# Two node stages of a graph kernel placed ahead of its convolutions, with the second one's norm made inside the two logits stages

### What does this kernel compute?

```python
loops = arange(n); s, d = concat([src, loops]), concat([dst, loops])
def gatv2_conv(x, Wl, Wr, att, bias):
    xl, xr = (x @ Wl).reshape(n, H, D), (x @ Wr).reshape(n, H, D)      # H = 4 heads, D = 128
    e = einsum('ehd,hd->eh', leaky_relu(xl[s] + xr[d], 0.2), att)
    alpha = softmax of e over the edges of each destination
    return segment_sum(alpha[:, :, None] * xl[s], d).mean(axis=1) + bias
h  = relu(layernorm(x))                                               # layer_norm below: with gain and shift
h1 = relu(layer_norm(gatv2_conv(h, ...1), g1, be1) + h)
h2 = layer_norm(gatv2_conv(h1, ...2), g2, be2) + h1
x  = x + h2
h3 = relu(layernorm(x))                                               # the input of the third layer
```

### Which lines change?

Both node stages run first, one after the other, and then the two convolutions' logits, softmax and aggregate. The second node stage now only projects, normalizes, adds the two inputs and writes the sum to X2: one GpSimd pass and one store a tile, with the sum on VectorE and the copy of the transposed tile on ScalarE. The last layernorm and the constant row of its 98 tiles are made in the logits stages, 49 tiles in each, one beside each edge tile: a load of X2, statistics on VectorE, square root and application on ScalarE, the row on VectorE in the first stage and on GpSimd in the second, two stores (H3 and a new table X3). Rings in the logits stages are shorter (gathered rows from 7 to 5 and 6, sloped from 4 to 3, logits from 3 to 2 in the first). The node stages make the mean weight themselves. In the aggregates GpSimd waits for a tile's weighing before its own work on it, and positions found in the first node stage are kept aside until the first aggregate's end.

```diff
-    each = 64 if spread else 128
+    each, R, X, L, Q, S = 64 if spread else 128, 6 if spread else 5, 5, 3 if spread else 2, 2, 3
+    node = lambda d: layer * N + d
...
-            hdx, hdx_out = m.sbs("hdx", [P, SUB, 2, D]), m.sems("hdx_out")
-        sloped, leaky = m.sbs("sloped", [P, TILE], n=H), m.sbs("leaky", [P, TILE], n=2 * H)
-        logit = [m.sbs(f"logit{j}_", [P, TILE], n=3) for j in range(2)]
+            hdx, hdx_out = m.sbs("hdx", [P, SUB, 2, D], n=R), m.sems("hdx_out", R)
+        sloped, leaky = m.sbs("sloped", [P, TILE], n=S), m.sbs("leaky", [P, TILE], n=2 * H)
+        logit = [m.sbs(f"logit{j}_", [P, TILE], n=L) for j in range(2)]
+        x2, h3, eps = m.sbs("x2", [P, SUB, D], n=X), m.sbs("h3", [P, SUB, D], n=Q), m.sb("eps", [P, 1])
+        norm = Norm(m, "norm", ring=X)
+        x2_in, x3_out, h3_out, h3_made, x3_made = m.sems("x2_in", X), m.sems("x3_out", X), m.sems("h3_out", Q), m.sem("h3_made"), m.sem("x3_made")
         hsT_ps, hdT_ps = m.ps("hsT_ps", [P, TILE]), m.ps("hdT_ps", [P, TILE])
...
+                def load_x2(d):
+                    past(sp, x3_out[d % X], 16 * (d // X))
+                    sp.dma_start(x2[d % X][:, :, :], node_rows(g.X2, node(d))).then_inc(x2_in[d % X], 16)
+
+                def store_node(d):
+                    sp.wait_ge(h3_made, d + 1)
+                    sp.dma_start(node_rows(g.H3, node(d)), h3[d % Q][:, :, :]).then_inc(h3_out[d % Q], 16)
+                    sp.wait_ge(x3_made, d + 1)
+                    sp.dma_start(node_rows(g.X3, node(d)), x2[d % X][:, :, :]).then_inc(x3_out[d % X], 16)
+
+                sweep(N, [(0, load if spread else store_rows), (3, store_logits), (4, store_node), (0, load_x2)])
...
+                def add_mlp_row(d):
+                    wait_alone(pool, h3_made, d + 1, own)
+                    for a in range(SUB):
+                        last = pool.tensor_tensor(x2[d % X][:, a, :], x2[d % X][:, a, :], g.mlp_row[:, :], ALU.add)
+                    last.then_inc(x3_made, 1)
+
+                def fetch(j):
+                    if j >= R:
+                        wait_alone(pool, turned_done, j - R + 1, own)
...
+                sweep(N, [(1 - R, fetch)] + ([(2, add_mlp_row)] if spread else []))
...
+                            turn_of, q = divmod(H * (2 * j + c) + h - S, H)
+                            past(act, leaky_made[turn_of % 2], H * (turn_of // 2) + q + 1)
+                            act.activation(sloped[(H * (2 * j + c) + h) % S][:, :], z[h][:, :], ACT.Copy, scale=SLOPE).then_inc(sloped_made[c], 1)
...
+                def normalize(d):
+                    act.wait_ge(norm.shift_done, d + 1)
+                    past(act, h3_out[d % Q], 16 * (d // Q))
+                    norm.apply(act, h3[d % Q], x2[d % X], d % X, ACT.Relu).then_inc(h3_made, 1)
+
+                act.wait_ge(eps_set, 1)
+                sweep(N, [(1, slope(0)), (2, normalize), (2, copy_dots(1))] + ([] if spread else [(0, copy_dst)]) +
+                      [(0, lambda d: norm.root(act, d % X, d + 1, eps)), (1, slope(1)), (1, copy_dots(0))])
...
+                def node_moments(d):
+                    dve.wait_ge(x2_in[d % X], 16 * (d // X + 1))
+                    norm.take_stats(dve, x2[d % X], d % X)
+                    norm.moments(dve, d % X, d + 1)
+
+                def add_mlp_row(d):
+                    dve.wait_ge(h3_made, d + 1)
+                    for a in range(SUB):
+                        last = dve.tensor_tensor(x2[d % X][:, a, :], x2[d % X][:, a, :], g.mlp_row[:, :], ALU.add)
+                    last.then_inc(x3_made, 1)
+
+                sweep(N, [(1, leak(0)), (0, node_moments)] + ([(0, spread_dst)] if spread else []) + [(0, diff), (1, leak(1))] +
+                      [(1, lambda d: norm.scales(dve, d % X, d + 1))] + ([] if spread else [(2, add_mlp_row)]))
...
+                def await_weighed(n):
+                    wait_alone(pool, weighed_made, H * (n + 1), own)
...
-                sweep(N, [(4, add_base), (0, make_base), (5, add_row) if final else (0, look_up)])
+                sweep(N, [(0, await_weighed), (4, add_base), (0, make_base), (5, add_row) if final else (0, look_up)])
                 if not final:
-                    wait_alone(pool, g.looked, 16 * SUB // 2 * N, own)
+                    wait_alone(pool, g.looked, 16 * (g.NTN + 2 * N), own)
                     pool.tensor_copy(g.idx[:, :, 12:14], pos[:, :, :, 0]).then_inc(pos_copied, 1)
-                    pool.wait_ge(pos_copied, 1)
+                    pool.tensor_copy(g.idx[:, :, 14:16], g.idx[:, :, 16:18]).then_inc(pos_copied, 1)
+                    pool.wait_ge(pos_copied, 2)
...
+        wl, heads, middle, wmean = m.sb("wl", [D, H * D]), m.sb("heads", [D, D]), m.sb("middle", [D, 1]), m.sb("wmean", [D, D])
...
-        base, scaled, res = (m.sbs(n, [P, SUB, D]) for n in ("base", "scaled", "res"))
+        base, scaled = (m.sbs(n, [P, SUB, D]) for n in ("base", "scaled"))
+        res = scaled if final else m.sbs("res", [P, SUB, D])
...
-                    sp.wait_ge(all_made, n + 1)
-                    sp.dma_start(node_rows(g.H3 if final else g.H2, n), h_out[r][:, :, :]).then_inc(out[r], 16)
-                    if final:
-                        sp.wait_ge(x_made, n + 1)
-                        sp.dma_start(node_rows(g.X2, n), x_out[r][:, :, :]).then_inc(out[r], 16)
-
-                node_stream(sp, nb, load, freed, store, 8 if final else 5)
+                    sp.wait_ge(sum_made if final else all_made, n + 1)
+                    sp.dma_start(node_rows(g.X2 if final else g.H2, n), res[r][:, :, :]).then_inc(out[r], 16)
+
+                node_stream(sp, nb, load, freed, store, 4 if final else 5)
...
-                def add_base(k, i):
-                    r, n = k % RING, i * NB + k
-                    pool.wait_ge(scaled_made, n + 1)
-                    pool.wait_ge(base_made, n + 1)
-                    past(pool, all_made, n + 1 - RING)
-                    past(pool, x_made, n + 1 - RING)
-                    pool.tensor_tensor(flat(res[r]), flat(scaled[r]), flat(base[r]), ALU.add).then_inc(sum_made, 1)
-
-                def add_bias(k, i):
-                    r, n = k % RING, i * NB + k
-                    pool.wait_ge(sum_made, n + 1)
-                    past(pool, out[r], n_out * turns(k, i))
-                    pool.tensor_tensor(flat(x_out[r]), flat(res[r]), b2[:, :], ALU.add).then_inc(x_made, 1)
-
-                if final:
-                    sweep(g.NTN, [(lag, at(step)) for lag, step in [(0, make_base), (3, add_base), (4, add_bias)]])
-                else:
-                    for n in range(g.NTN):
-                        make_base(n % NB, n // NB)
+                for n in range(g.NTN):
+                    make_base(n % NB, n // NB)
+                    if not final:
                         e, s = n // 2, n % 2
                         gather(pool, pos[:, e, s, :], g.POS[:, :], g.idx[:, e, 2 + s:3 + s]).then_inc(g.looked, 16)
-                    wait_alone(pool, g.looked, 16 * (2 * g.NTE + g.NTN), own)
-                    pool.tensor_copy(g.idx[:, :, 14:16], pos[:, :, :, 0]).then_inc(pos_copied, 1)
+                if not final:
+                    wait_alone(pool, g.looked, 16 * g.NTN, own)
+                    pool.tensor_copy(g.idx[:, :, 16:18], pos[:, :, :, 0]).then_inc(pos_copied, 1)
...
+                dve.tensor_reduce(out=heads[:, :], in_=wl[:, :].rearrange("p (h d) -> p d h", h=H), axis=AX.X, op=ALU.add).then_inc(wmean_step, 1)
...
+                dve.tensor_scalar(wmean[:, :], heads[:, :], middle[:, :], 1.0 / H, ALU.subtract, ALU.mult).then_inc(wmean_step, 1)
...
+                    if final:
+                        past(dve, out[r], 16 * turns(k, i))
+                    else:
+                        past(dve, all_made, n + 1 - RING)
...
-                def last_stats(k, i):
-                    dve.wait_ge(sum_made, i * NB + k + 1)
-                    last_norm.take_stats(dve, res[k % RING], k % RING)
-
-                steps = [(0, copy_turned), (2, invert), (2, scale)]
-                if final:
-                    steps += [
-                        (4, last_stats),
-                        (4, lambda k, i: last_norm.moments(dve, k % RING, i * NB + k + 1)),
-                        (5, lambda k, i: last_norm.invert(dve, k % RING, i * NB + k + 1)),
-                        (5, lambda k, i: last_norm.shifts(dve, k % RING, i * NB + k + 1))]
-                else:
-                    steps += [(3, finish)]
+                steps = ([] if final else [(0, copy_turned)]) + [(2, invert), (2, scale), (3, finish)]
                 sweep(g.NTN, [(lag, at(step)) for lag, step in steps])
 
             @block.scalar
             def _(act):
                 act.wait_ge(set_once, 1)
+
+                def copy_turned(k, i):
+                    n = i * NB + k
+                    act.wait_ge(turned_done, n + 1)
+                    past(act, o_done, n - 1)
```

(96 more changed lines are left out.)

83 lines of the change are left out of this document (39 added, 44 removed).

### What did one profiled run look like?

How to read it: one execution, slowest core, us unless ns; L and a number is a source line. 1 busy time by engine, 2 the same in 40 slices (tenths; PEclk the granted TensorE clock), 3 DMA queues, 4 the chain that set the end, 5 groups by cost and what they waited for, 6 DMA issues and landing times. The chain is left out here.

```text
span 4891.7 us, 65903 instructions
## 1 busy us (share of the span) xinstructions
PE 3456.6 (71%) x14380; PEld 1928.9 (39%) x14380; DVE 3293.0 (67%) x10332; ACT 2634.5 (54%) x7510; POOL 3052.6 (62%) x2834
## 2 busy tenths in 40 slices
PE   1533288445999789798999958869966639974332
PEld 1433133222433256565333325545632215543332
DVE  1322299775666689698777769969978868874332
ACT  1422399795666457576555526648877735540000
POOL 4777677787777378698533115559997710017776
PEclk9766599556999899899999979977778769985555
DMA  8433388895444299566322259968879957753331
GB/s 287 124 98 87 127 281 262 331 408 204 133 133 132 77 300 329 186 199 189 93 80 80 62 162 326 331 203 277 291 263 327 346 188 222 231 189 112 97 95 56
DMA packets 657425, 968.07 MB, mean 198 GB/s; under 512 B 106659, under 2 KB 291012, under 8 KB 655168
## 3 DMA queue, kind: packets, MB, share of 16 engines
q1 hardware_dynamic: 589216, 825.57, 50.2%
q0 software_dynamic: 65856, 113.13, 8.7%
q10 hardware_dynamic: 2016, 25.69, 1.3%
HBM read 614.43 MB, written 355.45 MB: 198 GB/s over the span
## 5 line engine op out<-in xcount | busy, mean ns | idle before, releaser
L948 DVE TENSOR_TENSOR conv_logits_leaky<-conv_logits_z,conv_logits_sloped 128x512 f32<-128x512 f32 x784 | 541.3, 691 | 236.4 <-ACT conv_logits_sloped L890 229.3
L890 ACT ACTIVATE conv_logits_sloped<-conv_logits_z 128x512 f32<-128x512 f32 x784 | 468.1, 597 | 299.7 <-PE conv_logits_z L860 150.1
L1198 PE MATMUL conv_aggregate_part<-conv_aggregate_weighed,conv_wlc 128*128 128x512 f32 x784 | 363.5, 606 | 48.2 <-DVE conv_aggregate_weighed L1280 48.2
L853 PE MATMUL conv_logits_z<-conv_logits_hdT,conv_logits_wsum 128*128 128x512 f32 x784 | 367.5, 612 | 1.3 <-ACT conv_logits_hdT L883 0.7
L860 PE MATMUL conv_logits_z<-diffT,conv_logits_wl 128*128 128x512 f32 x784 | 352.9, 593 | 0.0
L111 POOL DMA_INDIRECT conv_logits_hs<-H,idx x196 | 188.0, 959 | 247.7 <-PE conv_logits_hsT_ps L846 197.7
L1459 PEld LDWEIGHTS conv_nodes_o_ps<-conv_wmean,conv_nodes_hT 128*128 128x128 f32 x1568 | 216.9, 214 | 213.1 <-DVE conv_nodes_hT L1489 165.4
L1534 ACT ACTIVATE conv_nodes_squares<-conv_nodes_o_ps 128x128 f32<-128x128 f32 x784 | 204.2, 273 | 170.1 <-PE conv_nodes_o_ps L1459 170.0
L1280 DVE TENSOR_TENSOR conv_aggregate_weighed<-conv_aggregate_alpha,diffT 128x512 f32<-128x512 f32 x392 | 279.3, 772 | 7.3 <-DMA conv_aggregate_alpha<-ALPHA 7.3
L1459 PE MATMUL conv_nodes_o_ps<-conv_wmean,conv_nodes_hT 128*128 128x128 f32 x1568 | 258.1, 314 | 31.8 <-DVE conv_nodes_hT L1489 27.2
L111 POOL DMA_INDIRECT gat_logits_hs<-H,idx x196 | 222.6, 1136 | 59.8 <-issue 58.0
(11 more groups left out here) (288 smaller groups left out, 10393.3 us busy)
## 6 DMA issues: line engine op xcount, KB each, us to landing
conv_aggregate_alpha<-ALPHA SPq DMA_DIRECT2D x392, 256.0 KB, 5.6
HX<-gine_finish_hx SPq DMA_DIRECT2D x98, 512.0 KB
AGG<-gine_edges_zero ACTq DMA_DIRECT2D x14, 1792.0 KB
gine_mlp_x<-x SPq DMA_DIRECT2D x98, 256.0 KB, 3.0
gine_mlp_agg<-AGG SPq DMA_DIRECT2D x98, 256.0 KB, 3.7
YT<-gine_mlp_yT SPq DMA_DIRECT2D x98, 256.0 KB, 3.5
gine_finish_x<-x SPq DMA_DIRECT2D x98, 256.0 KB, 6.9
gine_finish_yT<-YT SPq DMA_DIRECT2D x98, 256.0 KB, 11.4
```

What stands on the lines that cost most here:

```text
L853: pe.matmul(z[h][:, :], wsum[:, h * D:(h + 1) * D], hdT[j % 3][:, :], start=True, stop=True).then_inc(z_done[0], 1)
L890: act.activation(sloped[h][:, :], z[h][:, :], ACT.Copy, scale=SLOPE).then_inc(sloped_made[c], 1)
L948: dve.tensor_tensor(leaky[H * c + h][:, :], z[h][:, :], sloped[h][:, :], ALU.max).then_inc(leaky_made[c], 1)
L1198: last = pe.matmul(part[n % 2][:, :], g.wlc[:, h * D:(h + 1) * D], weighed[n % 2][:, h, :], start=(h == 0), stop=(h == H - 1))
```

### How long did it take before?

| | us |
|---|---|
| time, median of 3 runs (4896.87 to 4916.69) | 4916.3 |
| the profiled execution's time | 4894.02 |
| its span | 4891.7 |
| busy in it: TensorE / VectorE | 3456.6 / 3293.0 |
| busy in it: GpSimd / ScalarE | 3052.6 / 2634.5 |

### Did it help?

New time over old: 0.9769, so faster.

The changed kernel took 4795.4 us (median of 4 runs, 4792.4 to 4799.0) against 4916.5; the ratio on record is 0.9769, 95% interval 0.9739 to 0.9799 (that of the medians is 0.9754). The two profiled executions differ by 94.7 us (spans 4891.7 and 4797.0), less than the 121 us between the medians, because the one before (4894.0 us) was 22 us shorter than its kernel's median and the one after 4 us longer.

| us | before | after | |
|---|---|---|---|
| first node stage | 286.1 | 288.6 | +2.5 |
| second node stage | 390.8 | 275.1 | -115.7 |
| first logits and softmax | 560.9 | 567.8 | +6.9 |
| first aggregate | 310.2 | 314.1 | +3.9 |
| second logits and softmax | 560.1 | 568.7 | +8.6 |

What follows compares the result with a forecast made beforehand. The prediction took GpSimd's three passes to bound the second node stage and TensorE to nearly fill the logits stages. Its terms, -100 + 6 + 12 + 36 = -46 us and a shorter drain, gave 4863 us, between 4805 and 4910.

Steps and rivals of the forecast that it cites:

- the slowing of the gathers: First logits stage: gathers slowed by VectorE's row addition, 72 us in full, half taken: plus 36 us.
- the zero for GpSimd's wait in the aggregates: Both aggregates: holding GpSimd until the weighing is done was put at zero.
- The second node stage will be like the first: Second node stage: without two GpSimd passes it takes about 290 us, ScalarE and TensorE in step: minus 100 us.
- The second logits stage: plus 12: Second logits stage: the moved norm work finds room, with 12 us added for lost alignment and drain.
- The mean weight made anew: Starts of both node stages: making the mean weight costs some 3 us each, an estimate, 6 us in the sum.
- a shorter drain: Drain, with no stage named: some further gain beyond the summed minus 46 us, minus 7 us.

### Why was the prediction right in direction and too small?

The kernel gained 2.3% (medians 4916.5 to 4795.4 us); 4863 us with a range from 4805 to 4910 was forecast. The main cause of the gain is the one forecast: the second node stage, bound by three GpSimd passes a tile, does one, and the norm and row that left it find room beside TensorE in the logits stages. That stage fell from 390.8 to 275.1 us. With two passes put back alone, whose results nobody reads, GpSimd was busy 359.3 of 360 us in its middle and the stage took 420.6; with the second store put back alone it took 301.0. Two steps failed: the slowing of the gathers, and the zero for GpSimd's wait in the aggregates.

The terms of the sum, as the prediction put them:

- *The second node stage will be like the first, about 290 us: minus 100.* It measured -115.7. The first node stage was no measure for it: VectorE is busy 227 of the 230 us in its middle, and TensorE's weight loads wait there for VectorE's copy (72.5 us in 240). In the second stage ScalarE took that copy, VectorE's sum takes 682 ns instead of 933, and TensorE is busy 230.0 of the middle 230.0 us.
- *Gathers in the first logits stage are slowed by the row's addition: plus 36, half of 72.* This step failed. The stage grew by 7.3 us, and the gathers went from 953 to 961 ns. I carried a mean (1136 ns) over from the third layer, where additions are 128x512 and 77 of 196 gathers were held by one. A gather waits for the rest of an addition that its start meets; where both repeat with the same period, as here, each meeting pushes the gathers back until little is left to wait for. Even with the row added by a single 128x512 instruction a tile, all but the first tiles lost only 0.02 to 0.04 us each, and the kernel took 4797.7 us.
- *The second logits stage: plus 12.* It grew by 8.9. VectorE is busy 424 of 529 us there and TensorE 499, as before. The 0.86 us a tile that the prediction gave VectorE were the statistics alone; with the smaller steps it got 53 us, 1.09 a tile, which found room too.
- *The mean weight made anew: 6, and a shorter drain: minus 7.* No row stood behind either. The first node stage grew by 2.5; the drain was not measured by itself.
- *Holding GpSimd until the weighing is done in the aggregates: zero.* This step failed too, and it is the largest miss; the prediction gave no reason for the zero. With that wait alone, the kernel before goes to 0.9916 of its time (interval 0.9879 to 0.9953), 23 us between the medians and 36 between the means. Part is the second aggregate (385.5 to 376.7 us); part is that the kernel before has two groups of times, 4888 to 4914 and 4948 to 4960 us, and with the wait there is one. Its profile, taken from the shorter group, showed none of this: there the first aggregate had fallen into its good position, with GpSimd's two additions not beside VectorE's weighing. In the changed kernel without the wait both ran beside it: the weighing took 1227 ns instead of 731, the stage 370.4 us instead of 314.1, and the kernel 4858.8 us, 63 more than with the wait. So without the wait the forecast of 4863 would have been nearly met, by accident: the bad position's cost would have hidden what the other terms had too high.

The stages behind the change took 9.2 us longer in all, 1251.8 us instead of 1242.6. Part of that is spread: they took 1246.5 to 1249.7 in the four experiments with the new order, and 1244.0 and 1245.6 in two further executions of the old one. The rest no run here explains. That the new order of the stages does nothing by itself was not tried, nor was the norm's move without the others.

### What carries over to other kernels?

Work that leaves a stage bound by one engine is worth that engine's time there only until the next engine fills the stage: GpSimd lost 236 us of work here and the stage 116, and then TensorE was busy throughout its middle. The work costs little where it lands if another engine fills that stage and nothing there waits for the work. When two engines add within SBUF in the same loop, their relative position decides what each addition costs (a tile's weighing took 2.7 us or 4.6); a semaphore wait that fixes the position is worth testing by itself, and a price of zero should not be read from a profile that happened to show the good position. Look at the spread of the times before: two groups of executions can be a sign of two such positions, though here the longer group was not profiled.

### What did the runs show of the hardware?

- A VectorE instruction on two SBUF tensors and a GpSimd addition slow each other: 682 to 1833 ns and 1269 to 1517 ns for 128x512 in one stage, 731 to 1227 ns for the weighing and 1273 to 1648 ns for a GpSimd addition in another.
- An indirect DMA's issue on GpSimd is held when its start meets such a VectorE addition (1.56 us at most in the rows shown, instead of 0.94), and not once it is 0.15 us under way. What in the issue is held, no run isolates. The Trainium skill ("SBUF — State Buffer", section "Who interferes with whom") says that in a probe `tensor_tensor` did not stall DMAs; for gathers issued by GpSimd, this trace shows that it does.
- A DMA busy share of 0.99 at 302 GB/s was no ceiling: the same stage with one more store moved 359 GB/s.
